# Layer 1 of a two-layer graph network: product, mark and mask 2048 wide, one PSUM buffer for turned pieces, five pieces turned by TensorE and three by DMA

## The chip, the cores and the metric

One core of one Trainium2 chip. The metric is the device time of the whole kernel in microseconds, as the median of several runs.

## The reference

8192 nodes with 256 features each (x) and a sparse weighted 8192 x 8192 matrix adj, about one entry in 256 of it non-zero. Layer 1 of the kernel is the attention layer:

```python
scores = x @ H_v                                  # one number per node
logits = where(adj != 0, adj * scores[None, :], lowest)
e = exp(logits - rowmax(logits)), zero where adj == 0
x = layernorm(x + (e / rowsum(e)) @ x)
```

The second layer adds the identity to adj, normalises it by the root of its row sums on both sides, multiplies it by x @ W.T, applies relu, adds x and normalises again. It needs the row sums of adj, which layer 1 collects on its way.

## The kernel before

Layer 1 (`attention_layer`) works on 64 blocks of 128 rows. A block is 128 x 8192 f32, in a ring of three slots (`logits`, SLOTS). A block has eight steps or pieces of 1024 columns (`GROUP`, `STEPS`), loaded by SP in four pairs of 2048. For every block:

- ScalarE sums a pair of adj (`sum_adj`, L339), 2048 wide, as soon as it is loaded.
- GpSimd multiplies a piece by the scores (`scale`, L304), 1024 wide. The product goes into the slot of the block after it, that is, the slot in which the block three earlier is just being used up. So it waits for that piece to have been turned.
- VectorE marks the zeros of a piece in the PSUM tensor `absent` (`mark`, L439), then adds mark and product and takes the row maximum (`mask`, L447, with a small memset ahead of it, L446). The mask frees the product's slot for the next load. Behind the last piece comes `finish_max` (L454 to L460), which gives the bias of the exponential.
- ScalarE takes the exponential (`exponentiate`, L347), 2048 wide.
- The weights must be turned (transposed) to be the stationary operand, and are split into a high and a low f16 part. Even pieces are turned by TensorE: eight transposes into PSUM (`turn`, L548), high part copied from PSUM by ScalarE (`high_from_psum`, L362), low part by VectorE (`low_from_psum`, L465). There are two PSUM buffers `turned`, so a turn waits for the low part of the piece two before. Odd pieces: ScalarE makes the high part as a row copy (`high_row`, L355), GpSimd the low part (L313), and SP turns both with two DMA transposes (L255).
- TensorE multiplies each of the eight tiles of a piece by the high and low halves of x (L570, L573) into `acc`. High and low parts lie in a ring of four places (`wT_hi`, `wT_lo`).
- A tail of small VectorE operations for the block before (`finish_block`, L476 to L502, placed by `TAIL`) and a store of y by SP. SP waits for the landing of that store at each block's end (L280).

Nothing is scheduled at run time. Each engine runs the same hardware loop, ten rounds of six blocks (`periods`), and goes through the steps k = 0 to 7 of a period in the order in which its `period` function is written. The constants `..._AHEAD` say how many steps ahead of the matmuls an operation stands: at step k the engine does the operation for piece (k + AHEAD) modulo 8 of this or a later block. In VectorE's period the order within a step is mark, tail, low part, mask, tail. In ScalarE's it is copy from PSUM, row copy, sum, exponential. In TensorE's it is turn, then matmuls. In GpSimd's it is scaling, then low part. Semaphores tie the engines together, and each engine waits in its own order, so all that is written behind a waiting instruction waits too.

## Time and profile before

| | |
|---|---|
| median of three runs | 3378.21 us (3371.32 to 3378.74) |
| the profiled execution's own time | 3380.82 us |
| its span | 3379.0 us |
| granted TensorE clock, mean | 0.988 |
| busy: TensorE, VectorE, ScalarE, GpSimd | 91%, 74%, 63%, 52% of the span |

The shares of the whole span mix two layers: GpSimd works only in layer 1, which takes the first 1870 us. They must be read by stage. A timeline row gives start, duration, engine and line of an instruction. Instructions of one engine overlap a little at their ends, so the distance between two starts, not the duration, is what one costs in a full stretch.

### The profile page before, as it was taken

The page shows a single profiled execution, that of the slowest core. Times are in us where ns is not written, and L with a number is a line of the kernel's source. Part 1 is how long each engine was busy: PE and PEld are TensorE (multiplying, and loading weights), DVE is VectorE, ACT ScalarE, POOL GpSimd, SP SyncE. Part 2 cuts the span into 40 slices and gives each one's busy share as a digit, 9 for nine tenths or more (in the row PEclk, how much of TensorE's full clock was granted, in tenths as well). Part 3 has the DMA queues.
Part 4 walks back from the last instruction along what each step waited for, and adds up shares of the span by engine and source line. Part 5 has one row for each costly group of instructions (what it writes and reads, how often), then busy time and mean ns, then how long its engine had stood idle before and what let it go on. Part 6 is the DMA issues. An engine that isn't in the chain of part 4 may idle for free. (4 is left out here: it accounts for less than half of the span.)

```text
span 3379.0 us, 51915 instructions
## 1 busy us (share of the span) xinstructions
PE 3084.8 (91%) x16900; PEld 2260.5 (67%) x16900; DVE 2497.2 (74%) x4639; ACT 2136.5 (63%) x2273; POOL 1741.4 (52%) x774
## 2 busy tenths in 40 slices
PE   0898989898889998989899799999999999999998
PEld 0555555555555555655566688888888888888886
DVE  7999989899999998999997765555555555555554
ACT  5888888788888787888886443343343444443333
POOL 4999999999999999999997000000000000000000
PEclk9999999999999999999999899999999999999999
DMA  6899999899999999999997765555555555555553
GB/s 238 223 243 230 246 230 243 222 247 230 248 227 248 225 248 222 246 238 243 235 238 170 268 213 198 189 198 191 205 190 199 197 190 198 184 190 191 196 194 111
DMA packets 667782, 730.09 MB, mean 216 GB/s; under 512 B 551856, under 2 KB 601456, under 8 KB 601456
## 3 DMA queue, kind: packets, MB, share of 16 engines
q1 hardware_dynamic: 667504, 726.54, 75.4%
q8 instruction: 155, 2.54, 0.3%
q14 instruction: 123, 1.01, 0.1%
HBM read 575.28 MB, written 16.94 MB: 175 GB/s over the span
## 5 line engine op out<-in xcount | busy, mean ns | idle before, releaser
L570 PE MATMUL acc<-x_parts,wT_hi 128*128 128x512 f16 x4096 | 1371.4, 384 | 173.9 <-DMA wT_lo<-logits 152.7
L304 POOL TENSOR_TENSOR logits<-logits,scores 128x1024 f32<-128x1024 f32 x512 | 1215.1, 2398 | 93.8 <-ACT logits L339 71.0
L573 PE MATMUL acc<-x_parts,wT_lo 128*128 128x256 f16 x4096 | 1127.8, 275 | 0.0
L846 DVE TENSOR_TENSOR edges_lo<-edges,edges_hi 128x1024 fp32r<-128x1024 f32 x512 | 627.4, 1226 | 665.4 <-ACT edges_hi L770 664.7
L770 ACT ACTIVATE edges_hi<-edges 128x1024 fp32r<-128x1024 f32 x512 | 542.8, 1061 | 869.3 <-PE a_acc L971 845.9
L570 PEld LDWEIGHTS acc<-x_parts,wT_hi 128*128 128x128 f16 x4096 | 404.6, 99 | 669.8 <-DMA wT_lo<-logits 179.6
L965 PE MATMUL a_acc<-edges_hi,support 128*128 128x512 f32 x2048 | 802.4, 392 | 18.2 <-DVE support L838 18.2
L971 PE MATMUL a_acc<-edges_hi,support 128*128 128x512 f32 x2048 | 797.8, 390 | 0.0
L968 PE MATMUL a_acc<-edges_lo,support 128*128 128x512 f32 x2048 | 797.5, 389 | 0.0
L439 DVE TENSOR_SCALAR absent<-logits 128x1024 f32<-128x1024 f32 x512 | 626.7, 1224 | 45.7 <-issue 31.1
L339 ACT ACTIVATE logits<-logits 128x2048 f32<-128x2048 f32 x256 | 488.4, 1908 | 270.5 <-DMA logits<-in_adj 269.7
L447 DVE CUSTOM_DVE_ANT_0 logits<-logits,absent 128x1024 f32<-128x1024 f32 x512 | 623.8, 1218 | 0.8
L313 POOL TENSOR_TENSOR logits<-logits,high 128x1024 f16<-128x1024 f32 x256 | 550.3, 2150 | 16.2 <-ACT high L355 16.2
L347 ACT ACTIVATE logits<-logits,exp_bias 128x2048 f32<-128x2048 f32 x256 | 509.3, 1990 | 8.6 <-DVE exp_bias L460 8.6
L965 PEld LDWEIGHTS a_acc<-edges_hi,support 128*128 128x128 f32 x2048 | 385.0, 188 | 97.8 <-DVE support L838 18.6
L971 PEld LDWEIGHTS a_acc<-edges_hi,support 128*128 128x128 f32 x2048 | 384.9, 188 | 80.5
L968 PEld LDWEIGHTS a_acc<-edges_lo,support 128*128 128x128 f32 x2048 | 385.1, 188 | 79.4
L573 PEld LDWEIGHTS acc<-x_parts,wT_lo 128*128 128x128 f16 x4096 | 405.0, 99 | 48.7
L465 DVE TENSOR_TENSOR wT_lo<-turned,wT_hi 128x1024 f16<-128x1024 f32 x256 | 311.0, 1215 | 21.1 <-ACT wT_hi L362 21.1
L548 PE MATMUL turned<-ident,logits 128*128 128x128 f32 x2048 | 267.3, 274 | 50.8 <-ACT logits L347 50.8
L548 PEld LDWEIGHTS turned<-ident,logits 128*128 128x128 f32 x2048 | 233.0, 141 | 81.4 <-ACT logits L347 51.3
L362 ACT ACTIVATE wT_hi<-turned 128x1024 f16<-128x1024 f32 x256 | 257.0, 1004 | 32.2 <-PE turned L548 31.9
(79 smaller groups left out, 1192.4 us busy)
## 6 DMA issues: line engine op xcount, KB each, us to landing
logits<-in_adj SPq DMA_DIRECT2D x256, 1024.0 KB, 5.2
edges<-in_adj_turned SPq DMA_DIRECT2D x256, 1024.0 KB, 4.8
y_rows<-y SPq DMA_DIRECT2D x64, 130.0 KB, 4.9
y_in<-y_rows SPq DMA_DIRECT2D x16, 520.0 KB, 3.8
x_again<-y_rows SPq DMA_DIRECT2D x16, 520.0 KB, 4.5
logits<-in_x SPq DMA_DIRECT2D x4, 2048.0 KB, 17.3
y<-in_x SPq DMA_DIRECT2D x64, 128.0 KB, 5.0
out<-own SPq DMA_DIRECT2D x16, 512.0 KB, 3.2
```

The lines of the kernel that those rows point to most:

```text
L304: pool.tensor_tensor(chunk(o + 1, k), chunk(o, k), scores[:, k * GROUP:(k + 1) * GROUP], ALU.mult).then_inc(scaled, 1)
L313: pool.tensor_tensor(low_place(o, kk), chunk(o, kk), high_place(o, kk), ALU.subtract).then_inc(low_ready, 1)
L347: act.activation(chunk(off, k, 2), chunk(off, k, 2), ACT.Exp, bias=exp_bias[:, u:u + 1], accum_out=pair_exp_sum[:, u, k // 2:k // 2 + 1]). ...
L439: dve.tensor_scalar(absent[:, :], chunk(off, k), 0.0, MASKED, ALU.is_equal, ALU.mult).then_inc(marked, 1)
L447: dve.tensor_tensor_reduce(chunk(off, k), chunk(off + 1, k), absent[:, :], 1.0, 2 * MASKED, ALU.add, ALU.max, step_max[:, u, k:k + 1]).the ...
L570: pe.matmul(acc[off % 2][:, :], wT_hi[:, k % RING, tile], x_parts[:, j, :, :].rearrange("p a d -> p (a d)"), start=(j == 0), stop=(j == NB ...
L573: mm = pe.matmul(acc[off % 2][:, D:2 * D], wT_lo[:, k % RING, tile], x_parts[:, j, 0, :], start=False, stop=(j == NB - 1), skip_group_chec ...
L770: act.activation(high[:, k % RING, :], edges[:, c % PLACES, k % 2 * GROUP:(k % 2 + 1) * GROUP], ACT.Copy).then_inc(hi_ready, 1)
L846: dve.tensor_tensor(low[:, k % RING, :], edges[:, k // 2 % PLACES, k % 2 * GROUP:(k % 2 + 1) * GROUP], high[:, k % RING, :].bitcast(F32), ...
L965: pe.matmul(acc[t % 2][h][:, :], support[:, j, 0, half], high[:, k % RING, cols], start=(j == 0), stop=False, skip_group_check=True)
L968: pe.matmul(acc[t % 2][h][:, :], support[:, j, 0, half], low[:, k % RING, cols], start=False, stop=False, skip_group_check=True)
L971: mm = pe.matmul(acc[t % 2][h][:, :], support[:, j, 1, half], high[:, k % RING, cols], start=False, stop=(j == NB - 1), skip_group_check=True)
```

## The change

All of it is in `attention_layer`. Scaling, mark and mask work on pairs of pieces, 2048 columns, four times a block. `absent` grows to 2048 columns and takes the PSUM space of one of the two `turned` buffers, so a turn waits for the low part of the piece just before it. Pieces 0, 2, 4, 6 and 7 are turned by TensorE, pieces 1, 3 and 5 by DMA. The ring of four places becomes three places for TensorE's pieces and two for those of the DMA, and `high` has one buffer for each of pieces 1, 3 and 5. The distances change: row copies, low parts on GpSimd and DMA transposes stand one step earlier relative to the matmuls than before, as do low parts from PSUM. GpSimd now does its low part ahead of the scaling of the same step. A scaling waits for the last piece turned by TensorE up to its second piece, and for its second piece where that is turned by DMA.

```diff
...
-    EXP_AHEAD, HIGH_AHEAD, LOW_AHEAD, DMA_AHEAD, PE_AHEAD, PSUM_LOW_AHEAD = 6, 5, 4, 3, 3, 2
-    HIGHS = 3
+    EXP_AHEAD, HIGH_AHEAD, LOW_AHEAD, DMA_AHEAD, PE_AHEAD, PSUM_LOW_AHEAD = 6, 6, 5, 4, 3, 3
+    BY_PE, BY_DMA = [0, 2, 4, 6, 7], [1, 3, 5]
+    PE_PLACES, DMA_PLACES = 3, 2
...
-        high = sb("high", [P, HIGHS, GROUP], F16)
-        wT_hi = sb("wT_hi", [P, RING, GROUP], F16)
-        wT_lo = sb("wT_lo", [P, RING, GROUP], F16)
+        high = sb("high", [P, len(BY_DMA), GROUP], F16)
+        dma_hi = sb("dma_hi", [P, DMA_PLACES, GROUP], F16)
+        dma_lo = sb("dma_lo", [P, DMA_PLACES, GROUP], F16)
+        pe_hi = sb("pe_hi", [P, PE_PLACES, GROUP], F16)
+        pe_lo = sb("pe_lo", [P, PE_PLACES, GROUP], F16)
         y = sb("y", [P, SLOTS, ROW], F32)
-        step_max = sb("step_max", [P, SLOTS, STEPS], F32)
+        pair_max = sb("pair_max", [P, SLOTS, PAIRS], F32)
...
-        turned = [ctx.enter_context(nc.psum_tensor(f"turned{i}", [P, GROUP], F32)) for i in range(2)]
+        turned = ctx.enter_context(nc.psum_tensor("turned", [P, GROUP], F32))
         acc = [ctx.enter_context(nc.psum_tensor(f"acc{i}", [P, 2 * D], F32)) for i in range(2)]
-        absent = ctx.enter_context(nc.psum_tensor("absent", [P, GROUP], F32))
+        absent = ctx.enter_context(nc.psum_tensor("absent", [P, 2 * GROUP], F32))
...
-        dma_turned = [sem(f"dma_turned{i}") for i in range(RING)]
+        dma_turned = [sem(f"dma_turned{i}") for i in range(DMA_PLACES)]
...
+        def dma_piece(r, off, k):
+
+            return len(BY_DMA) * number(r, off) + BY_DMA.index(k)
+
+        def pe_piece(r, off, k):
+
+            return len(BY_PE) * number(r, off) + BY_PE.index(k)
+
+        def dma_place(off, k):
+
+            return dma_piece(0, off, k) % DMA_PLACES
+
+        def pe_place(off, k):
+
+            return pe_piece(0, off, k) % PE_PLACES
+
+        def await_place(eng, r, off, k, kinds, places):
+
+            i = kinds.index(k) - places
+            back, i = divmod(i, len(kinds))
+            if not static_below(r, number(r, off) + back, 0):
+                eng.wait_ge(multiplied, STEPS * number(r, off + back) + kinds[i] + 1)
+                return True
+            return False
+
         def await_dma_turned(eng, r, off, k):
 
-            eng.wait_ge(dma_turned[k % RING], 32 * (2 * number(r, off) + k // RING + 1))
+            rounds = UNROLL * len(BY_DMA) // DMA_PLACES * r + dma_piece(0, off, k) // DMA_PLACES
+            eng.wait_ge(dma_turned[dma_place(off, k)], 32 * (rounds + 1))
...
-            return high[:, (PAIRS * off + k // 2) % HIGHS, :]
+            return high[:, BY_DMA.index(k), :]
...
             def turn(r, off, k):
-                sp.wait_ge(low_ready, PAIRS * number(r, off) + k // 2 + 1)
+                sp.wait_ge(low_ready, dma_piece(r, off, k) + 1)
                 sp.sem_inc(carried, 1)
-                g = STEPS * number(r, off) + k
-                if not static_below(r, g, RING):
-                    sp.wait_ge(multiplied, g - RING + 1)
+                if await_place(sp, r, off, k, BY_DMA, DMA_PLACES):
                     sp.sem_inc(carried, 1)
-                for to, of in ((wT_hi, high_place(off, k)), (wT_lo, low_place(off, k))):
-                    sp.dma_start_transpose(to[:, k % RING, :].rearrange("p (t i) -> p t i", i=P), of
-                                           ).then_inc(dma_turned[k % RING], 16)
+                u = dma_place(off, k)
+                for to, of in ((dma_hi, high_place(off, k)), (dma_lo, low_place(off, k))):
+                    sp.dma_start_transpose(to[:, u, :].rearrange("p (t i) -> p t i", i=P), of
+                                           ).then_inc(dma_turned[u], 16)
 
             def period(r, off, t):
...
-                    if there and kk % 2 == 1:
+                    if there and kk in BY_DMA:
...
-                        sp.wait_ge(masked, STEPS * number(r, o - 1) + kk + 2)
+                        sp.wait_ge(masked, PAIRS * number(r, o - 1) + kk // 2 + 1)
...
-                if t == -2 and k % 2 == 0:
+                if t == -2:
...
-                elif k % 2 == 0:
-                    pool.wait_ge(pe_turned, PAIRS * number(r, off) + k // 2 + 1)
                 else:
-                    await_dma_turned(pool, r, off, k)
+                    last = max(i for i in BY_PE if i <= k + 1)
+                    pool.wait_ge(pe_turned, pe_piece(r, off, last) + 1)
+                    if k + 1 in BY_DMA:
+                        await_dma_turned(pool, r, off, k + 1)
                 pool.wait_ge(adj_summed, PAIRS * number(r, o) + k // 2 + 1)
-                pool.tensor_tensor(chunk(o + 1, k), chunk(o, k), scores[:, k * GROUP:(k + 1) * GROUP],
-                                   ALU.mult).then_inc(scaled, 1)
+                pool.tensor_tensor(chunk(o + 1, k, 2), chunk(o, k, 2),
+                                   scores[:, k * GROUP:(k + 2) * GROUP], ALU.mult).then_inc(scaled, 1)
 
             def period(r, off, t):
                 for k in range(STEPS):
-                    scale(r, off, t, k)
                     o, there, kk = ahead(off, t, k, LOW_AHEAD)
-                    if there and kk % 2 == 1:
-                        pool.wait_ge(high_ready, PAIRS * number(r, o) + kk // 2 + 1)
+                    if there and kk in BY_DMA:
+                        pool.wait_ge(high_ready, dma_piece(r, o, kk) + 1)
...
+                    if k % 2 == 0:
+                        scale(r, off, t, k)
...
             def high_row(r, off, k):
-                if not static_below(r, PAIRS * number(r, off) + k // 2, HIGHS):
-
-                    await_dma_turned(act, r, off + (k - 2 * HIGHS) // STEPS, (k - 2 * HIGHS) % STEPS)
+                if not static_below(r, number(r, off), 1):
+
+                    await_dma_turned(act, r, off - 1, k)
...
             def high_from_psum(r, off, k):
-                g = STEPS * number(r, off) + k
-                act.wait_ge(pe_turned, PAIRS * number(r, off) + k // 2 + 1)
-                if not static_below(r, g, RING):
-                    act.wait_ge(multiplied, g - RING + 1)
-                act.activation(wT_hi[:, k % RING, :], turned[k // 2 % 2][:, :],
-                               ACT.Copy).then_inc(hi_ready, 1)
+                act.wait_ge(pe_turned, pe_piece(r, off, k) + 1)
+                await_place(act, r, off, k, BY_PE, PE_PLACES)
+                act.activation(pe_hi[:, pe_place(off, k), :], turned[:, :], ACT.Copy).then_inc(hi_ready, 1)
 
             def period(r, off, t):
...
-                    if there and kk % 2 == 0:
+                    if there and kk in BY_PE:
...
-                    if there and kk % 2 == 1:
+                    if there and kk in BY_DMA:
...
             def mark(r, off, k):
-                g = STEPS * number(r, off) + k
-                if k % 2 == 0:
-                    dve.wait_ge(adj_summed, PAIRS * number(r, off) + k // 2 + 1)
-                if not static_below(r, g, 1):
-                    dve.wait_ge(masked, g)
-                dve.tensor_scalar(absent[:, :], chunk(off, k), 0.0, MASKED, ALU.is_equal, ALU.mult
+                m = PAIRS * number(r, off) + k // 2
+                dve.wait_ge(adj_summed, m + 1)
+                if not static_below(r, m, 1):
+                    dve.wait_ge(masked, m)
+                dve.tensor_scalar(absent[:, :], chunk(off, k, 2), 0.0, MASKED, ALU.is_equal, ALU.mult
...
             def mask(r, off, k):
-                u, g = off % SLOTS, STEPS * number(r, off) + k
-                dve.wait_ge(marked, g + 1)
-                dve.wait_ge(scaled, g + 1)
-                dve.memset(carrier[:, k:k + 1], 0.0)
-                dve.tensor_tensor_reduce(chunk(off, k), chunk(off + 1, k), absent[:, :], 1.0, 2 * MASKED,
-                                         ALU.add, ALU.max,
-                                         step_max[:, u, k:k + 1]).then_inc(masked, 1)
+                u, m = off % SLOTS, PAIRS * number(r, off) + k // 2
+                dve.wait_ge(marked, m + 1)
+                dve.wait_ge(scaled, m + 1)
+                dve.memset(carrier[:, k // 2:k // 2 + 1], 0.0)
+                dve.tensor_tensor_reduce(chunk(off, k, 2), chunk(off + 1, k, 2), absent[:, :], 1.0,
+                                         2 * MASKED, ALU.add, ALU.max,
+                                         pair_max[:, u, k // 2:k // 2 + 1]).then_inc(masked, 1)
 
             def finish_max(r, off):
                 u, b = off % SLOTS, number(r, off)
-                dve.wait_ge(masked, STEPS * b + STEPS)
-                dve.tensor_reduce(row_max[:, u:u + 1], step_max[:, u, :], AX_X,
+                dve.wait_ge(masked, PAIRS * b + PAIRS)
+                dve.tensor_reduce(row_max[:, u:u + 1], pair_max[:, u, :], AX_X,
...
             def low_from_psum(r, off, k):
-                dve.wait_ge(hi_ready, PAIRS * number(r, off) + k // 2 + 1)
-                dve.tensor_tensor(wT_lo[:, k % RING, :], turned[k // 2 % 2][:, :],
-                                  wT_hi[:, k % RING, :], ALU.subtract).then_inc(lo_ready, 1)
+                dve.wait_ge(hi_ready, pe_piece(r, off, k) + 1)
+                u = pe_place(off, k)
+                dve.tensor_tensor(pe_lo[:, u, :], turned[:, :], pe_hi[:, u, :],
+                                  ALU.subtract).then_inc(lo_ready, 1)
...
-                    if there:
+                    if there and kk % 2 == 0:
...
-                    if low and kl % 2 == 0:
+                    if low and kl in BY_PE:
                         low_from_psum(r, oo, kl)
-                    if there:
+                    if there and kk % 2 == 0:
                         mask(r, o, kk)
-                        if kk == STEPS - 1:
+                        if kk == STEPS - 2:
...
             def turn(r, off, k):
-                m = PAIRS * number(r, off) + k // 2
-                pe.wait_ge(exp_done, m + 1)
-                if not static_below(r, m, 2):
-                    pe.wait_ge(lo_ready, m - 1)
+                pe.wait_ge(exp_done, PAIRS * number(r, off) + k // 2 + 1)
+                if not static_below(r, pe_piece(r, off, k), 1):
+                    pe.wait_ge(lo_ready, pe_piece(r, off, k))
...
-                    mm = pe.transpose(turned[k // 2 % 2][:, i * P:(i + 1) * P],
+                    mm = pe.transpose(turned[:, i * P:(i + 1) * P],
...
-                    if there and kk % 2 == 0:
+                    if there and kk in BY_PE:
...
-                    if k % 2 == 0:
-                        pe.wait_ge(lo_ready, PAIRS * number(r, off) + k // 2 + 1)
+                    if k in BY_PE:
+                        pe.wait_ge(lo_ready, pe_piece(r, off, k) + 1)
+                        hi, lo = pe_hi[:, pe_place(off, k), :], pe_lo[:, pe_place(off, k), :]
...
+                        hi, lo = dma_hi[:, dma_place(off, k), :], dma_lo[:, dma_place(off, k), :]
...
-                        pe.matmul(acc[off % 2][:, :], wT_hi[:, k % RING, tile],
+                        pe.matmul(acc[off % 2][:, :], hi[:, tile],
...
-                        mm = pe.matmul(acc[off % 2][:, D:2 * D], wT_lo[:, k % RING, tile],
+                        mm = pe.matmul(acc[off % 2][:, D:2 * D], lo[:, tile],
```

## Rows read from the trace of the kernel before

**Rows 1.** The page, costliest groups: GpSimd's two kinds of work.
```profile
L304 POOL TENSOR_TENSOR logits<-logits,scores 128x1024 f32<-128x1024 f32 x512 | 1215.1, 2398 | 93.8 <-ACT logits L339 71.0
L313 POOL TENSOR_TENSOR logits<-logits,high 128x1024 f16<-128x1024 f32 x256 | 550.3, 2150 | 16.2 <-ACT high L355 16.2
```

**Rows 2.** Windows table: layer's stretch, a quiet block, last blocks, a loop turn.
```profile
core 0: us, PE busy (x) PEld busy (x) DVE busy (x) ACT busy (x) POOL busy (x), PEclk, DMA share, GB/s
139.50:1867.20 1727.70, 1559.95 (x9981) 999.45 (x9979) 1569.12 (x3193) 1427.91 (x1474) 1650.63 (x734) 0.98 0.93 233
854.46:881.45 26.99, 25.74 (x169) 16.59 (x167) 25.66 (x52) 24.24 (x26) 26.99 (x13) 1.00 0.95 237
1824.83:1849.12 24.29, 24.29 (x162) 16.01 (x161) 7.00 (x16) 15.79 (x17) 9.03 (x5) 1.00 0.68 119
...
624.00:651.00 27.00, 19.58 (x118) 12.11 (x119) 19.45 (x42) 15.90 (x18) 20.12 (x10) 0.87 0.77 182
```

**Rows 3.** Timeline of GpSimd, one round: start us, us, engine line.
```profile
853.87 4.70 POOL L304 TENSOR_TENSOR logits<-logits,scores 128x1024 f32<-128x1024 f32 x2
858.54 2.13 POOL L313 TENSOR_TENSOR logits<-logits,high 128x1024 f16<-128x1024 f32 x1
860.63 4.68 POOL L304 TENSOR_TENSOR logits<-logits,scores 128x1024 f32<-128x1024 f32 x2
```

**Rows 4.** Timeline of VectorE in the same quiet block.
```profile
856.38 0.06 DVE L446 MEMSET carrier<- 128x1 f32 x1 [0.24 <-POOL logits L304]
...
857.56 0.16 DVE L479 RECIPROCAL exp_inv<-exp_sum 128x1 f32<-128x1 f32 x1
...
857.69 1.22 DVE L439 TENSOR_SCALAR absent<-logits 128x1024 f32<-128x1024 f32 x1
858.82 1.21 DVE L465 TENSOR_TENSOR wT_lo<-turned,wT_hi 128x1024 f16<-128x1024 f32 x1
859.96 1.22 DVE L447 CUSTOM_DVE_ANT_0 logits<-logits,absent 128x1024 f32<-128x1024 f32 x1
...
861.10 0.21 DVE L483 TENSOR_SCALAR factor<-exp_inv,present 128x1 f32<-128x1 f32 x1
861.28 1.23 DVE L439 TENSOR_SCALAR absent<-logits 128x1024 f32<-128x1024 f32 x1
...
864.32 0.48 DVE L491 SCALAR_TENSOR_TENSOR y<-acc,factor,y 128x256 f32<-128x256 f32 x1
864.71 1.22 DVE L439 TENSOR_SCALAR absent<-logits 128x1024 f32<-128x1024 f32 x1
```

**Rows 5.** Timeline of all engines in the last blocks, GpSimd no longer scaling.
```profile
1828.77 1.04 PE L548 MATMUL turned<-ident,logits 128*128 128x128 f32 x8
...
1829.64 0.38 PE L570 MATMUL acc<-x_parts,wT_hi 128*128 128x512 f16 x1
...
1829.84 1.02 ACT L362 ACTIVATE wT_hi<-turned 128x1024 f16<-128x1024 f32 x1 [2.12 <-PE turned L548]
...
1830.76 1.05 ACT L355 ACTIVATE high<-logits 128x1024 f16<-128x1024 f32 x1
1830.90 1.22 DVE L465 TENSOR_TENSOR wT_lo<-turned,wT_hi 128x1024 f16<-128x1024 f32 x1 [3.69 <-ACT wT_hi L362]
...
1831.89 2.13 POOL L313 TENSOR_TENSOR logits<-logits,high 128x1024 f16<-128x1024 f32 x1 [3.93 <-ACT high L355]
...
1834.84 1.04 PE L548 MATMUL turned<-ident,logits 128*128 128x128 f32 x8
```

**Rows 6.** Waits of VectorE and ScalarE, layer 1: us in total, times, longest.
```profile
DVE absent L439 <- issue: 31.1, 19, 3.9
...
ACT logits L339 <- DMA logits<-in_adj: 260.1, 140, 6.8
```

**Rows 7.** VectorE on 256 elements, second layer: timeline row, then the page's group.
```profile
1881.51 1.38 DVE L831 TENSOR_SCALAR y_in<-y_in,gain_in 128x256 f32<-128x256 f32 x4
...
L831 DVE TENSOR_SCALAR y_in<-y_in,gain_in 128x256 f32<-128x256 f32 x64 | 22.1, 409 | 0.6
```

More of the change, by code:

```diff
@@ L101, in attention_layer @@
         factor = sb("factor", [P, SLOTS], F32)
-        carrier = sb("carrier", [P, STEPS], F32)
+        carrier = sb("carrier", [P, PAIRS], F32)
         tail_carrier = sb("tail_carrier", [P, 1], F32)
@@ L108, in attention_layer @@
         x_all = logits[:, 1:3, :].rearrange("p a (t d) -> p (a t) d", d=D)
-        early = wT_lo[:, :, :].rearrange("p a j -> p (a j)").bitcast(F32)
+        early = dma_lo[:, :, :].rearrange("p a j -> p (a j)").bitcast(F32)
         h_row = early[:, 0:D]
```

## The prediction

> **What bounds the kernel now.** I read the summary by engine, then the grouped instructions, then the windows table, then the timelines of GpSimd, VectorE and the layer's end. Layer 1 (the attention layer, 64 blocks of 128 rows) is the part that changes. It ends near 1869 us; the 1510 us behind it are the second layer, which the diff does not touch. The first tail operation of a block comes at 139.5 us for the first block and at 1867.2 us for the last [rows 2]: 1727.7 us for 63 steps from block to block, 27.42 us each.
>
> In an undisturbed block GpSimd is busy for all of 26.99 us, VectorE for 25.66, TensorE for 25.74, which includes the overlap of its last matmuls [rows 2]. GpSimd repeats two scalings and one low part: 4.67 us from the start of the two to the low part, 2.09 from there to the next two [rows 3]. Four such rounds make 27.0 us. So a quiet block is bound by GpSimd, which waits for nobody; the others have slack. Three more facts come from rows. With GpSimd done, the last 1.8 blocks run at 24.29 us, which is what TensorE needs for a block of four turned pieces [rows 2, 5]. The 61.2 blocks before it would take 61.2 x 27.0 = 1652 us, 1727.7 - 43.7 = 1684 us were measured, so some 31 us are disturbances. They sit at the ten turns of the hardware loop (one per six blocks): the window 624:651 has GpSimd busy for only 20.12 us of 27 and a granted clock of 0.87 [rows 2], and there VectorE stands still for "issue", up to 3.9 us [rows 6]. That is 3 us lost per turn.
>
> **The change part by part.**
>
> Scaling 2048 wide: 8 scalings become 4. Two of 1024 take 4.70 us as a pair [rows 3]. What one start costs on GpSimd the rows bound only: nothing at least, 0.1 us at most (duration over start-to-start distance is 0.04, and a scaling is 2.4 us long [rows 1]). I take 0.04: 4.62 from start to start, 4.66 long. The Trainium skill (GPSIMD Engine Reference, "Elementwise — side-by-side cycle accounting") states 4497 ns for a two-input f32 operation of 2048 elements; with it the sum below would be 0.3 us lower. The low parts on GpSimd fall from four to three, 2.1 us each. GpSimd then needs 4 x 4.62 + 3 x 2.1 = 24.8 us per block. Its own bound falls by 2.2 us.
>
> Mark and mask 2048 wide: VectorE starts a 1024-wide mark and the next operation 1.13 to 1.14 us apart, a mask with its small memset 1.18 [rows 4]. Four operations of 256 elements start 0.324 apart ((1.38 - 0.409) / 3, [rows 7] and its mean), so 1024 more elements cost (1.14 - 0.324) / 768 x 1024 = 1.09 us: 2.23 for a mark or a mask, 2.27 with the memset. Bounds are 1.00 and 1.14 for that step. The Trainium skill (VectorE: DVE Perf Modes, "The TRN2 errata") says that an operation pays a fixed cost once whatever its size, and that large tiles amortize it; by the 151 cycles it gives for an addition (0.157 us) each operation saved would be worth three times my 0.05. VectorE gains 8 x 0.05 = 0.4 us and about 0.5 us of small waits between mask and next mark, and takes one more low part from PSUM, 1.14 [rows 4]. It needs 4 x 4.46 + 5 x 1.14 + 2.4 for the small operations = 25.9 us.
>
> A fifth piece turned by TensorE: one turn takes 0.87 us until the next matmul (1828.77 to 1829.64 [rows 5]), so TensorE needs 24.29 + 0.87 = 25.16. ScalarE swaps one 1.05 us row copy for one 1.02 us copy from PSUM: nothing. DMA transposes fall from 8 to 6 a block; the DMA share was 0.95 in the quiet block [rows 2]. Loads should arrive earlier, but ScalarE's 260 us of waiting for them [rows 6] mostly costs nothing now, so I count nothing.
>
> By engines alone the block would fall to 25.9 us. But all engines work in a written order, and three edits lengthen a path that runs through four of them. **The closed path.** I take the order of the loops with the new distances. TensorE's turn of the next block's piece 0 waits, because there is one PSUM buffer, for VectorE's low part of piece 7. ScalarE copies piece 0 from PSUM and only behind it makes the row copy of piece 3. GpSimd's low part of piece 3 waits for that copy, and behind it in its order stand: scaling 6+7, low part 5, scaling 0+1. VectorE's mask of 0+1 needs this whole scaling, and behind the mask stand two small tail operations, mark 2+3, a tail operation, low part 6, mask 2+3, a tail operation, and low part 7, where the path closes, one block later. The sum:
> - VectorE: mask 2.27, tail 0.13 + 0.07 + 0.18, mark 2.23, tail 0.39, low 1.14, mask 2.23, tail 0.39, low 1.23 = 10.26 [rows 4] (the 0.07 is a wait between the two tail operations, as from ScalarE to GpSimd).
> - to TensorE 0.08 (no row; the gaps of [rows 5] are 0.04 to 0.08). Turn start to copy start 1.07, copy to row copy 0.92, row copy to GpSimd's start 1.13 [rows 5].
> - GpSimd: 2.10 + 4.62 + 2.10 + 4.66 [rows 3], and 0.10 to VectorE (about 0.1 from the end of the first scaling of 853.87 to the memset at 856.38 [rows 3, 4]).
>
> Together 27.04 us. No engine is full at that pace, and the block takes what it takes now. With all uncertain terms low (three VectorE steps by 0.09, GpSimd by 0.06 each for two, 0.05 in gaps) it is 26.6, with all high 27.25.
>
> What is on no path: GpSimd's scaling 4+5 waits for DMA piece 5, issued after the matmuls of piece 1; by the sums above it lands 3 us before it is needed. The three `high` buffers, the two DMA places and the three TensorE places are free before their turn comes. The load of the third pair is issued behind the wait for the y store on SP and lands about 1 us before ScalarE reads it; a late one is covered for 3.8 us more, since ScalarE then stands waiting for TensorE's turn 7 anyway. Without that cover, the delay enters at the copy of piece 7.
>
> Loop turns: VectorE's stop of up to 3.9 us now meets 1.1 us of slack instead of 1.3, SP's stop delays piece 5 and the third load as now. I keep 3 us per turn; bounds are 1 and 6 (20 us less, 30 more). Start: the first row maximum waits for one mask of 2.27 instead of 1.18, +1.1. End: 1.8 blocks bound by TensorE, 1.8 x 0.87 = +1.6.
>
> The sum: 61.2 x 0.04 = +2.4, +1.1, +1.6 = +5.1 on the profiled execution's 3380.8 us: 3386. That execution lies 2.6 us above the median of 3378.2, so for the median I say 3383 us.
>
> **Rivals.**
> - Faster, the next path: if the first path is open somewhere (my low ends together with a start cost of GpSimd near the page's), the next closed one binds. It differs between turn 0 and low part 5: two steps of matmuls (5.20 from 1829.64 to 1834.84 [rows 5]) and turn 2. It sums to 10.26 + 0.08 + 0.87 + 5.20 + 1.07 + 0.92 + 1.13 + 2.10 + 4.66 + 0.10 = 26.39: 61.2 x -0.61 = -37, so 3343 us. For it: it rests on fewer GpSimd starts. Against it: every link of the first path is a wait that the code states.
> - Faster, no path: VectorE alone at 25.9 binds, -67: 3313 us. It would need slack in both paths, and I find none.
> - Slower: TensorE now idles 1.6 us ahead of turn 7 in every block and then has 0.27 us of slack until turn 0, which is on the path. If its granted clock falls there, the matmuls of step 4 at 1.2 GHz instead of 2.4 lie on the path. The stage shows 0.98 on average [rows 2], so 4% of it, 1.08 us per block, at the lower level. If all of that falls between turn 7 and turn 0, half of it is added: 0.54 x 61.2 = +33, so 3416 us. It decides once a fall costs more than the 0.27 us. For it: the falls of now come behind waits of TensorE, and the new wait stands right ahead of the critical step. Against it: TensorE idles less in all (1.9 us instead of 2.7). The Trainium skill (TensorE: Matmul & The Clock Gate, "A second HAM failure mode: psum-queue depth-cycling") describes a clock that swings where bursts are cut by small pauses, which is this rival.
>
> **How the numbers follow.** The forecast, 3383 us with its own range 3362 to 3400, gets 0.45. The next path gets 0.18, no path 0.07, the slower rival 0.30. A measurement of this kernel tells about 0.3%, 10 us, from no change. Of the forecast's 0.45, 0.05 lie below that bound and 0.10 above it, so faster 0.30, same 0.30, slower 0.40. The range runs from below the next path (3343) to above the slower rival (3416) with the loop turns' uncertainty: 3335 to 3425.
>
> **What would show it.** Right: a quiet block near 27.0 us, and GpSimd no longer full but waiting 1 to 2 us for ScalarE's row copy ahead of one low part in three; VectorE waiting for GpSimd at two masks; TensorE waiting for VectorE ahead of turn 7. Wrong: a quiet block of 26.4 with GpSimd waiting ahead of low part 5 only; or 25.9 with VectorE full; or blocks well over 27 behind rows of slow matmuls, or behind ScalarE waiting for loads, which would mean that the DMA terms were mis-sized.

## The result and the profile after

The changed kernel takes 3357.06 us (median of four runs, 3355.95 to 3358.38) against 3376.22 us for the kernel before (four runs). The ratio is 0.9939 with a 95% interval of 0.9923 to 0.9955: faster by 0.6%. I had forecast 3383 us, no gain. The time lies within the range of 3335 to 3425, but the sign of the change was missed.

The page of the changed kernel, its span and the groups that answer to [rows 1] and to the marks and masks:

```profile
span 3354.0 us, 51435 instructions
L333 POOL TENSOR_TENSOR logits<-logits,scores 128x2048 f32<-128x2048 f32 x256 | 1176.0, 4607 | 59.0 <-ACT logits L369 58.9
L465 DVE TENSOR_SCALAR absent<-logits 128x2048 f32<-128x2048 f32 x256 | 586.5, 2291 | 26.9 <-issue 26.3
L473 DVE CUSTOM_DVE_ANT_0 logits<-logits,absent 128x2048 f32<-128x2048 f32 x256 | 584.9, 2285 | 0.2
L341 POOL TENSOR_TENSOR logits<-logits,high 128x1024 f16<-128x1024 f32 x192 | 411.5, 2143 | 185.8 <-ACT high L385 185.8
```

GpSimd is the engine that changed its part: it was never idle in a quiet block, and now it stands still for 186 us in all ahead of its low parts, waiting for ScalarE's row copy.

The windows table of the changed kernel answers to [rows 2]: the layer between the first and the last tail operation, one quiet block, and one block with a turn of the loop in it.

```profile
142.80:1843.50 1700.70, 1601.91 (x10492) 1048.67 (x10490) 1589.12 (x2284) 1440.33 (x1475) 1487.95 (x428) 1.00 0.80 217
851.97:878.86 26.89, 25.61 (x170) 16.80 (x169) 25.95 (x39) 23.45 (x25) 24.44 (x8) 1.00 0.82 233
768.91:798.20 29.29, 26.24 (x172) 16.78 (x169) 25.93 (x39) 24.12 (x25) 25.09 (x8) 1.00 0.82 206
```

A quiet block takes 26.89 us, and no engine is full in it: TensorE 25.61, VectorE 25.95, GpSimd 24.44. Of the 60 steps from block to block ahead of the layer's last three, 50 lie within 0.06 us of 26.89, nine hold a turn of the loop and take 29.3 to 29.6 us, and one takes 28.1. The kernel before was less even.

The gain can be split by the start of the first tail operation on `y` of each block:

| | before | after | difference |
|---|---|---|---|
| first block's tail operation | 139.5 | 142.8 | +3.3 |
| 60 steps, at the quiet pace of 27.0 and 26.885 | 1620.0 | 1613.1 | -6.9 |
| 60 steps, what is left | 44.6 | 23.5 | -21.1 |
| last three steps | 63.1 | 64.1 | +1.0 |
| from there to the end | 1511.8 | 1510.5 | -1.3 |
| span | 3379.0 | 3354.0 | -25.0 |

So the larger part of the gain, 21.1 us, does not lie in the pace of a quiet block. It lies in the blocks that are longer than that. The hardware loop has nine turns between its ten rounds, not ten as I wrote. Of the 44.6 us that were left before, 26.2 lie in the nine blocks with a turn, 13.7 in the nine blocks right behind one and 4.7 in the other 42. After the change it is 22.5, 1.2 and -0.2. So the blocks with a turn lost only 3.7 us, those right behind a turn 12.5, and the others 4.9.

The closed path of the prediction can be read off the timeline of the changed kernel, here in order of time over one block and a half, engines mixed:

```profile
829.22 1.22 DVE L492 TENSOR_TENSOR pe_lo<-turned,pe_hi 128x1024 f16<-128x1024 f32 x1
...
830.49 1.09 PE L574 MATMUL turned<-ident,logits 128*128 128x128 f32 x8
...
831.70 1.02 ACT L390 ACTIVATE pe_hi<-turned 128x1024 f16<-128x1024 f32 x1 [0.74 <-PE turned L574]
...
832.62 1.05 ACT L385 ACTIVATE high<-logits 128x1024 f16<-128x1024 f32 x1
...
833.74 2.14 POOL L341 TENSOR_TENSOR logits<-logits,high 128x1024 f16<-128x1024 f32 x1 [2.02 <-ACT high L385]
...
835.84 4.56 POOL L333 TENSOR_TENSOR logits<-logits,scores 128x2048 f32<-128x2048 f32 x1
...
840.36 2.14 POOL L341 TENSOR_TENSOR logits<-logits,high 128x1024 f16<-128x1024 f32 x1
...
842.46 9.07 POOL L333 TENSOR_TENSOR logits<-logits,scores 128x2048 f32<-128x2048 f32 x2
...
847.15 0.06 DVE L472 MEMSET carrier<- 128x1 f32 x1 [0.39 <-POOL logits L333]
...
849.76 2.29 DVE L465 TENSOR_SCALAR absent<-logits 128x2048 f32<-128x2048 f32 x1
...
852.36 1.22 DVE L492 TENSOR_TENSOR pe_lo<-turned,pe_hi 128x1024 f16<-128x1024 f32 x1
...
856.10 1.22 DVE L492 TENSOR_TENSOR pe_lo<-turned,pe_hi 128x1024 f16<-128x1024 f32 x1
```

From the low part of piece 7 at 829.22 to the next one at 856.10 are 26.88 us. With the rows of VectorE that are left out here, each row starts right behind the one that releases it. Link by link, from start to start: low part to turn 1.27, turn to copy 1.21, copy to row copy 0.92, to GpSimd 1.12, low 2.10, scaling 6+7 4.52, low 2.10, scaling 0+1 until the mask's memset 4.69, VectorE's chain 8.95. GpSimd waits 2.02 us at the start of its part of the path: it has the time, and it stands on the path all the same.

### The profile page after: what moved, and what is told of

It reads as the page before. It is cut to its first block and busy times, and to the rows that moved or that the text cites. A ratio compares the mean times of both kernels' runs of the same rounds, so it can differ in the third digit from the quotient of the medians.

```text
span 3354.0 us, 51435 instructions
## 1 busy us (share of the span) xinstructions
PE 3125.5 (93%) x17412; PEld 2309.1 (69%) x17412; DVE 2519.2 (75%) x3679; ACT 2147.8 (64%) x2273; POOL 1576.0 (47%) x454
## 5 line engine op out<-in xcount | busy, mean ns | idle before, releaser
L333 POOL TENSOR_TENSOR logits<-logits,scores 128x2048 f32<-128x2048 f32 x256 | 1176.0, 4607 | 59.0 <-ACT logits L369 58.9
L598 PE MATMUL acc<-x_parts,pe_hi 128*128 128x512 f16 x2560 | 849.1, 380 | 12.1 <-issue 12.1
L601 PE MATMUL acc<-x_parts,pe_lo 128*128 128x256 f16 x2560 | 699.0, 273 | 0.0
L465 DVE TENSOR_SCALAR absent<-logits 128x2048 f32<-128x2048 f32 x256 | 586.5, 2291 | 26.9 <-issue 26.3
L473 DVE CUSTOM_DVE_ANT_0 logits<-logits,absent 128x2048 f32<-128x2048 f32 x256 | 584.9, 2285 | 0.2
L598 PE MATMUL acc<-x_parts,dma_hi 128*128 128x512 f16 x1536 | 509.6, 379 | 0.0
L341 POOL TENSOR_TENSOR logits<-logits,high 128x1024 f16<-128x1024 f32 x192 | 411.5, 2143 | 185.8 <-ACT high L385 185.8
L390 ACT ACTIVATE pe_hi<-turned 128x1024 f16<-128x1024 f32 x320 | 327.4, 1023 | 257.5 <-PE turned L574 257.5
L598 PEld LDWEIGHTS acc<-x_parts,pe_hi 128*128 128x128 f16 x2560 | 251.0, 98 | 302.8 <-issue 18.0
L601 PE MATMUL acc<-x_parts,dma_lo 128*128 128x256 f16 x1536 | 418.7, 273 | 0.0
```

The lines of the kernel that those rows point to most:

```text
L333: pool.tensor_tensor(chunk(o + 1, k, 2), chunk(o, k, 2), scores[:, k * GROUP:(k + 2) * GROUP], ALU.mult).then_inc(scaled, 1)
L465: dve.tensor_scalar(absent[:, :], chunk(off, k, 2), 0.0, MASKED, ALU.is_equal, ALU.mult).then_inc(marked, 1)
L473: dve.tensor_tensor_reduce(chunk(off, k, 2), chunk(off + 1, k, 2), absent[:, :], 1.0, 2 * MASKED, ALU.add, ALU.max, pair_max[:, u, k // 2: ...
L598: pe.matmul(acc[off % 2][:, :], hi[:, tile], x_parts[:, j, :, :].rearrange("p a d -> p (a d)"), start=(j == 0), stop=(j == NB - 1), skip_g ...
L601: mm = pe.matmul(acc[off % 2][:, D:2 * D], lo[:, tile], x_parts[:, j, 0, :], start=False, stop=(j == NB - 1), skip_group_check=True)
```

## The experiments

Blocks are read as the distance between the same tail operation of two blocks, times are medians.

**Row copy first.** One edit in ScalarE's `period`:

```diff
+                    o, there, kk = ahead(off, t, k, HIGH_AHEAD)
+                    if there and kk in BY_DMA:
+                        high_row(r, o, kk)
                     o, there, kk = ahead(off, t, k, PE_AHEAD)
                     if there and kk in BY_PE:
                         high_from_psum(r, o, kk)
-                    o, there, kk = ahead(off, t, k, HIGH_AHEAD)
-                    if there and kk in BY_DMA:
-                        high_row(r, o, kk)
```

> The changed kernel with one edit: in a step, ScalarE makes the row copy (for a DMA piece) ahead of the copy from PSUM. Theory A (the closed path VectorE low part 7, turn 0, copy 0, row copy 3, GpSimd low 3, scaling 6+7, low 5, scaling 0+1, mask 0+1 sets the quiet block of 26.89 us): the row copy no longer waits for a turn, both closed paths of the prediction open, VectorE binds at 25.9 to 26.1 us a block, 60 x -0.9 = -54, so about 3303 us. Rival B (the single PSUM buffer alone, turn - copy - low part in VectorE's order, without GpSimd, sets the block): still 26.89 us and 3357 us.

3304.62 us, ratio 0.9785 (0.9768 to 0.9801) to the kernel before. The windows table of this run, a quiet block and the turn behind it:

```profile
881.90:907.86 25.96, 25.61 (x170) 16.80 (x168) 25.87 (x39) 23.56 (x25) 24.46 (x8) 1.00 0.84 233
907.86:936.67 28.81, 27.13 (x177) 17.31 (x174) 25.83 (x38) 24.94 (x25) 25.81 (x9) 1.00 0.77 220
```

25.96 us, and VectorE is busy for 25.87 of them. Exchanging two instructions on an engine with 3 us of slack gave 0.93 us per block. No work was taken away: the time was the wait. This shows that the pace hung on the row copy's place behind the copy from PSUM, and refutes the rival that the single PSUM buffer alone sets the pace. The exchange opens both closed paths of the prediction at once; which of the two was the pace, the next run tells.

**Scaling of 1024.** The changed kernel with the scalings cut back:

```diff
-                pool.tensor_tensor(chunk(o + 1, k, 2), chunk(o, k, 2),
-                                   scores[:, k * GROUP:(k + 2) * GROUP], ALU.mult).then_inc(scaled, 1)
+                for h in (0, 1):
+                    ins = pool.tensor_tensor(chunk(o + 1, k + h), chunk(o, k + h),
+                                             scores[:, (k + h) * GROUP:(k + h + 1) * GROUP], ALU.mult)
+                ins.then_inc(scaled, 1)
```

> The changed kernel with each scaling cut back into two of 1024 columns (mask still waits for both). Theory A: one start of a scaling costs 0.14 us on GpSimd (4.66 for two against 4.52 for one) and two of the four scalings lie on the closed path: quiet block 26.89 + 0.28 = 27.17 us, time +17, about 3374 us, although GpSimd waits 2.4 us in every block. Rival B (GpSimd is not on the path): its waits shrink, the block stays 26.89 us, 3357 us.

3377.97 us, 21 more than the changed kernel. A quiet block in the windows table:

```profile
889.07:916.24 27.17, 25.62 (x170) 16.80 (x168) 25.96 (x39) 23.46 (x25) 25.01 (x12) 1.00 0.83 221
```

27.17 us as expected to the last digit: 0.28 = 2 x 0.14, though four scalings were cut. Only the two on the path count; the other closed path holds one scaling and would have given 0.14. The time rose by 21 us where 60 x 0.28 is 17; the rest is at the turns, where the block behind one now takes 28.6 us in seven cases. Without the wide scaling nothing is left of the gain of the whole change: ratio 0.9998 (0.9989 to 1.0008) to the kernel before.

**Mark and mask of 1024**, in the changed kernel, two halves one after the other for each:

```diff
-                dve.tensor_scalar(absent[:, :], chunk(off, k, 2), 0.0, MASKED, ALU.is_equal, ALU.mult
-                                  ).then_inc(marked, 1)
+                for h in (0, 1):
+                    ins = dve.tensor_scalar(absent[:, h * GROUP:(h + 1) * GROUP], chunk(off, k + h), 0.0,
+                                            MASKED, ALU.is_equal, ALU.mult)
+                ins.then_inc(marked, 1)
...
-                dve.memset(carrier[:, k // 2:k // 2 + 1], 0.0)
+                for h in (0, 1):
+                    dve.memset(carrier[:, k + h:k + h + 1], 0.0)
...
```

> The changed kernel with each mark and each mask cut back into two of 1024. On the closed path lie two masks and one mark: + 0.07 (1.18 + 1.14 against 2.25), + 0.05, + 0.10 = 0.2 us, block 27.1 us, + 13, about 3370 us. Rival (the closed path does not run through VectorE's marks and masks, and VectorE has slack of 0.9 us): 26.89 us, 3357 us.

3378.65 us, ratio 1.0001 (0.9992 to 1.0011) to the kernel before. A quiet block:

```profile
861.74:888.83 27.09, 25.58 (x169) 16.79 (x168) 26.42 (x55) 23.43 (x25) 24.39 (x8) 1.00 0.81 227
```

27.10 us, 0.21 more, as the three operations on the path cost. The time rose by 22 us instead of 13; 60 x 0.21 is 13, and the rest is at the turns, where five of the blocks behind a turn take 28.4 us. VectorE's busy time rose by 0.47, more than twice what the block lost. This run and the one before it each give back the whole gain, so their shares can't be added.

**Scaling first.** The changed kernel with GpSimd's order of before:

```diff
                 for k in range(STEPS):
+                    if k % 2 == 0:
+                        scale(r, off, t, k)
                     o, there, kk = ahead(off, t, k, LOW_AHEAD)
...
-                    if k % 2 == 0:
-                        scale(r, off, t, k)
```

> The changed kernel with GpSimd's scaling ahead of its low part in a step, as it was before the change. Theory A: scaling 6+7 and 0+1 no longer stand behind low parts 3 and 5, so the closed path opens at another link than in the run with the row copy first; the DMA pieces come one scaling later. Block 25.9 to 26.4 us, time 3303 to 3330 us. Rival B: 26.89 us, 3357 us. If the DMA pieces come too late: TensorE waits for them and the block is 26.9 or longer.

3412.28 us: neither theory had it slower. My expectation was wrong. The timeline of GpSimd, ScalarE and TensorE in this run says why the quiet block did not get shorter:

```profile
881.08 1.09 PE L574 MATMUL turned<-ident,logits 128*128 128x128 f32 x8 [0.33 <-DVE pe_lo L492]
...
882.29 1.02 ACT L390 ACTIVATE pe_hi<-turned 128x1024 f16<-128x1024 f32 x1 [0.99 <-PE turned L574]
883.21 1.05 ACT L385 ACTIVATE high<-logits 128x1024 f16<-128x1024 f32 x1
884.15 1.90 ACT L369 ACTIVATE logits<-logits 128x2048 f32<-128x2048 f32 x1
...
886.22 4.56 POOL L333 TENSOR_TENSOR logits<-logits,scores 128x2048 f32<-128x2048 f32 x1 [0.92 <-ACT logits L369]
```

Scaling 6+7 no longer waits for the row copy, but for the sum of pair 6+7, which stands behind the same copy of piece 0. The path closes by another door. It goes on through low part 3, scaling 0+1, low part 5, which now stands ahead of scaling 2+3, and the mask of 2+3 at 904.12. From low part 7 at 879.81: 1.27 + 1.21 + 1.86 + 2.07 + 4.52 + 2.10 + 11.28 to that mask. This block itself ends late, as ScalarE waits 2.12 us for a load. In the block before it, mask and low part 7 are 2.65 us apart (877.16 to 879.81), and with that the path is 26.96 us; 26.95 is the pace of the quiet blocks. Neither my prediction nor this expectation had listed this second link. It accounts for 4 of the 55 us by which the run is slower than the changed kernel. Another 28 lie in the blocks with a turn (32.5 us instead of 29.4), the rest in other long blocks. What goes with them: counted from low part 7, the transposes on SP come 3 to 8 us later than in the changed kernel and the loads behind them 4 to 7, and ScalarE waits 113 us for loads instead of 11. That this lateness is their cause was not tested.

**Scaling first, row copy and sum first.** As above, and on ScalarE both ahead of the copy from PSUM.

> GpSimd's scaling ahead of its low part, as in the run that came out slower, and on ScalarE both the row copy and the sum ahead of the copy from PSUM. Theory (that run stayed at 26.95 us because scaling 6+7 then waited for the sum of 6+7, which stands behind the copy of piece 0 just as the row copy does): now open, VectorE binds at 25.96 us a block; turns still dear because the DMA pieces come a scaling later; about 3310 to 3325 us. Rival (the scaling-first order itself is slow, by late DMA pieces): 26.9 us a block, 3400 us or more.

3552.30 us, ratio 1.0513 (1.0496 to 1.0531), far from the 3310 to 3325 that I expected. The waits of layer 1 from 139 to 1800 us (us in total, times, longest):

```profile
POOL logits L333 <- ACT logits L369: 291.0, 90, 6.8
...
DVE pe_lo L492 <- ACT pe_hi L390: 213.0, 134, 3.7
ACT logits L369 <- DMA logits<-in_adj: 196.7, 55, 7.5
```

A sum waits for a load. Put ahead of the copy from PSUM, a late load now holds up the copy, VectorE's low part and the next turn. No block is quiet any more (28 to 32 us, those with a turn 31.5 to 35.6). That the loads are late because they stand behind the later transposes on SP fits the rows, but I did not test it alone; why these blocks are as long as they are stays open.

**Twelve blocks to a round**, in both kernels, to price the turns:

```diff
-    UNROLL = 6
+    UNROLL = 12
...
-            return 2 * r + off // SLOTS + 1
+            return UNROLL // SLOTS * r + off // SLOTS + 1
...
-            with eng.Fori(0, 10) as r:
+            with eng.Fori(0, 5) as r:
```

> The changed kernel with twelve blocks to a round of the hardware loop instead of six, five turns instead of ten. If a turn costs what the steps from block to block show (about 29.3 against 26.89 us, 2.4 us): -12, about 3345 us, with plain blocks at 26.89. If the long blocks come from something that recurs every six blocks whatever the loop (a rival): no change, 3357 us.

> The kernel before the change with twelve blocks to a round of the loop, five turns instead of ten. Its 60 steps from block to block hold 44.6 us more than 60 x 27.0, 4.5 us for each turn. If all of that hangs on the turns: -22, about 3355 us, so the changed kernel's gain at the turns is gone by half and the ratio of the two with twelve blocks is about 3345 to 3355. Rival (the excess in the blocks behind a turn comes from DMA crowding at any place): less than half of it goes, 3368 us or more.

Changed kernel: 3345.11 us, -12.0, so 2.4 us per turn. Kernel before: 3361.68 us against 3380.11 in the same series, -18.4, so 3.7 us per turn (both have five turns fewer, four instead of nine). In the trace, what its 60 steps hold above 60 x 27.0 falls from 44.6 to 28.4 us, which is 3.2 per turn; executions of this kernel differ by more than that. So 29 to 33 of the 44.6 us go with the number of turns. The rest stays whatever their number, in steps of 27.4 to 28.5 us. With four turns the two kernels still differ by 16.6 us instead of 19.2. So of the 21.1 us only 7 to 12 go with the number of turns (nine times 3.2 to 3.7, less nine times 2.4), and 9 to 14 are long blocks of the kernel before that fewer turns do not remove.

**What makes a turn dear.** First the timelines at a turn. In the kernel before, SP and GpSimd:

```profile
1126.52 2.07 SPq L244 DMA_DIRECT2D y_rows<-y  x1
...
1126.68 2.12 POOL L313 TENSOR_TENSOR logits<-logits,high 128x1024 f16<-128x1024 f32 x1
...
1136.00 1.28 SPq L255 DMA_TRANSPOSE wT_hi<-high  x1
...
1140.62 2.35 POOL L304 TENSOR_TENSOR logits<-logits,scores 128x1024 f32<-128x1024 f32 x1 [2.76 <-DMA wT_lo<-logits]
```

In the changed one, SP and VectorE:

```profile
782.94 0.35 SPq L273 DMA_DIRECT2D y_rows<-y  x1
789.68 0.36 SPq L248 DMA_DIRECT2D logits<-in_adj  x1
...
790.02 2.29 DVE L465 TENSOR_SCALAR absent<-logits 128x2048 f32<-128x2048 f32 x1 [2.82 <-issue]
```

SP waits for its y store to land, goes round the loop and comes back 9.5 and 6.7 us after the store. In the kernel before, the first thing then due is the transposes of piece 3, whose low part GpSimd had ready at 1128.80, 7.2 us earlier, and which GpSimd needs for scaling 3; it waited 2.76 us, and as it was full, all of it counted. In the changed kernel a load comes first, which has time. What counts there, as I read it, is VectorE's own stop.

SP does not stand still at the turns alone. It waits for the store in every block, and far longer in the kernel before than in the changed one (layer 1, us in total, times, longest):

```profile
SPq L280 <- DMA y_rows<-y: 293.1, 63, 7.8
SPq L308 <- DMA y_rows<-y: 101.9, 63, 2.9
```

A store takes 4.9 us from issue to landing before and 2.0 after, and no run looked at why. The prediction had no term for it.

Three runs tested parts of this. The kernel before with the wait for the store half a block later:

```diff
                 for k in range(STEPS):
+                    if k == 4 and does(t, -2):
+                        sp.wait_ge(y_stored, 16 * number(r, off - 1))
+                        sp.sem_inc(y_free, 1)
...
-                if does(t, -1):
+                if t == NB:
                     sp.wait_ge(y_stored, 16 * number(r, off))
-                    sp.sem_inc(y_free, 1)
```

> The kernel before the change; SP waits for the landing of a y store half a block later instead of at the block's end, so that it no longer stands behind the store when it comes to the turn of the loop. Theory (a turn costs 4.5 us there because SP comes 3 us too late to the transposes of piece 3, and GpSimd, full, waits for them): the quiet block stays 27.0, the excess per turn falls from 4.5 to 1 to 2 us, -25 to -35, about 3348 us. Rival (SP's lateness is not what counts, or its own stop at the turn is the whole of it): 3378 us.

3350.81 us against 3378.55, ratio 0.9922 (0.9899 to 0.9945). SP's timeline at a turn:

```profile
1110.17 1.14 SPq L244 DMA_DIRECT2D y_rows<-y  x1
1117.23 1.27 SPq L255 DMA_TRANSPOSE wT_hi<-high  x1
```

7.1 us instead of 9.5 from the store to the transposes. Quiet blocks keep 27.0 us. The 60 steps hold 17.3 us more than 60 x 27.0 instead of 44.6, that is 1.9 per turn, and GpSimd waits for no transposes at the one shown. Over the layer its waits for transposes and for ScalarE's sums fell like this, kernel before first:

```profile
POOL logits L304 <- ACT logits L339: 23.1, 26, 1.9
POOL logits L304 <- DMA wT_lo<-logits: 22.2, 9, 3.7
...
POOL logits L306 <- ACT logits L341: 11.7, 12, 1.8
POOL logits L306 <- DMA wT_lo<-logits: 6.1, 5, 1.5
```

The edit moves the wait in all blocks, not only at the turns. The blocks with a turn hardly changed (25.5 us above the quiet pace instead of 26.2). Those right behind one fell from +13.7 to -6.8, and the others from +4.7 to -1.4. So SP's wait for the store made most of the excess in the blocks behind a turn and in the stray ones, and moving this one wait in the kernel before gives more (28 us) than the whole change.

The changed kernel with more traffic:

```diff
+                    if k == 3 and does(t, 0):
+                        sp.dma_start(extra[bass.ds(number(r, off) * P, P), :],
+                                     adj[bass.ds(number(r, off) * P, P), 0:GROUP]).then_inc(extra_done, 16)
```

> The changed kernel with a 512 KB copy from DRAM to DRAM added in each block, so that the DMA engines are about as busy as before the change (0.93 instead of 0.80). It computes nothing. If turns cost less after the change because of the lighter DMA load: quiet block still 26.89, turns from 2.4 to about 4.5, +20, about 3377 us. If it is the distances and the slack of the engines: turns stay near 2.4 to 3 us, 3357 to 3363 us.

3356.53 us, no change. The windows table of this run, the layer and a part of it:

```profile
139.00:1800.00 1661.00, 1565.69 (x10236) 1024.30 (x10234) 1579.89 (x2255) 1426.19 (x1460) 1485.81 (x427) 1.00 0.89 240
800.00:950.00 150.00, 142.74 (x936) 93.35 (x934) 144.87 (x207) 131.90 (x135) 136.35 (x41) 1.00 0.94 251
```

The share of the DMA engines is 0.89 over the layer (139 to 1800 us), 0.94 in the part, against 0.80 without the copy; it did not quite reach the 0.93 of before. Two thirds of the relief taken back changed nothing, so the two transposes fewer per block are hardly what made the turns cheap.

The kernel before with the new distances only:

```diff
-    EXP_AHEAD, HIGH_AHEAD, LOW_AHEAD, DMA_AHEAD, PE_AHEAD, PSUM_LOW_AHEAD = 6, 5, 4, 3, 3, 2
+    EXP_AHEAD, HIGH_AHEAD, LOW_AHEAD, DMA_AHEAD, PE_AHEAD, PSUM_LOW_AHEAD = 6, 6, 5, 4, 3, 2
```

> The kernel before the change with only the distances of the change for the DMA pieces: row copy, low part on GpSimd and DMA transposes one step earlier. Widths, buffers and the split of four and four stay. Theory T1 (the turns cost less after the change because the DMA pieces have a step more of cover while SP stands still): quiet block still 27.0 us (GpSimd full), excess per turn from 4.5 to about 2.5, -20, about 3358 us. Theory T2 (they cost less because no engine but VectorE is full and the DMA engines are less busy): excess stays 4 to 5, 3378 us.

3411.12 us, ratio 1.0088 (1.0070 to 1.0106): slower, with 3.5 to 6 us at the turns and many steps of 29 us besides. This does not settle T1: with a ring of four places a transpose one step earlier waits for matmuls that have only just ended, so the run changed the places' cover as well. It shows that the distances alone, with the old ring, do not make the turns cheap. That the new rings are what they need was not tested. So which of the edits took the excess out of the changed kernel is read from the timelines and not shown by a run.

**The wide scaling alone**, in the kernel before:

```diff
-                elif k % 2 == 0:
-                    pool.wait_ge(pe_turned, PAIRS * number(r, off) + k // 2 + 1)
                 else:
-                    await_dma_turned(pool, r, off, k)
+                    pool.wait_ge(pe_turned, PAIRS * number(r, off) + k // 2 + 1)
+                    await_dma_turned(pool, r, off, k + 1)
...
+                pool.tensor_tensor(chunk(o + 1, k, 2), chunk(o, k, 2),
+                                   scores[:, k * GROUP:(k + 2) * GROUP], ALU.mult).then_inc(scaled, 2)
...
+                    if k % 2 == 0:
+                        scale(r, off, t, k)
```

> The kernel before the change with only the scaling widened to 2048 (mark and mask stay 1024, two PSUM buffers, four pieces turned by DMA). GpSimd then needs 4 x 4.52 + 4 x 2.10 = 26.5 us a block instead of 27.0. If it stays the bound: 26.5, with the same turns 3348 us. Rival (a scaling now needs the DMA piece of its second half 2.3 us earlier and masks wait for whole pairs, so a path through the DMA takes over): 27.0 or more, 3378 us or slower.

3433.38 us, ratio 1.0163 (1.0137 to 1.0190). GpSimd at a turn:

```profile
833.09 4.52 POOL L303 TENSOR_TENSOR logits<-logits,scores 128x2048 f32<-128x2048 f32 x1 [7.26 <-DMA wT_lo<-logits]
837.57 2.16 POOL L313 TENSOR_TENSOR logits<-logits,high 128x1024 f16<-128x1024 f32 x1
```

The rival was right: less work on the full engine, and a slower kernel, as a pair needs its DMA piece earlier. Most blocks take 27.3 to 28.5 us and GpSimd waits 129 us for DMA pieces in all. In the changed kernel the width is usable; whether the new distances, the fifth piece of TensorE or the split rings make it so was not tested one by one.

**The best of these.** The changed kernel with the row copy first and thirty blocks to a round.

> The changed kernel with the row copy first (25.96 us a block) and thirty blocks to a round of the loop, two turns instead of ten. A turn costs 28.8 - 25.96 = 2.8 us there: -23, about 3282 us. Rival (a longer loop body costs as much in fetching instructions): 3305 us or more, with stray long blocks.

3280.72 us, ratio 0.9711 (0.9689 to 0.9732) to the kernel before, 76 us faster than the changed one. The windows table of 28 blocks without a turn, and of the turn in the middle:

```profile
167.49:895.13 727.64, 716.95 (x4706) 470.19 (x4704) 724.03 (x1037) 659.90 (x673) 685.49 (x197) 1.00 0.88 233
895.13:924.00 28.87, 26.40 (x174) 17.11 (x172) 25.84 (x38) 24.29 (x25) 25.05 (x9) 1.00 0.79 213
```

VectorE is busy for 724.03 of 727.64 us there.

## Why the prediction was wrong, step by step

**What bounds the kernel before.** Right for quiet blocks. But "some 31 us are disturbances ... 3 us lost per turn" was mis-sized. I took the last 1.8 blocks out at 24.29 us. The last three steps took 63.1 us together, so 1664.6 us fall to 60 steps, and 44.6 us to the disturbances; with nine turns, 5.0 for each, of which 3.2 to 3.7 hang on the number of turns. The prices of [rows 2] were right; the division of the stretch was not.

**The scalings.** "I take 0.04" for the start of a scaling: it is about 0.14 (4.67 for two [rows 3] against 4.52 for one, and the run with 1024 wide scalings gives 0.28 for two). My upper end of 0.1 was too low as well. That term is 0.20 of the quiet block, 12 us over 60 blocks. With the measured one the prediction's sum is 26.84; 26.89 was measured, so the other misses nearly cancel. The price that the Trainium skill states (GPSIMD Engine Reference, "Elementwise — side-by-side cycle accounting"), 4497 ns for 2048 elements, is nearer to the 4.56 us of the trace than my 4.66.

**Mark and mask.** 2.21 and 2.25 where I had 2.23 and 2.27; the step cost 0.21 per block when undone. The 0.157 us for each operation of the Trainium skill (VectorE: DVE Perf Modes, "The TRN2 errata") is the difference between duration and elements: 2.29 us is (2048 + 151) / 0.96. But two operations in a row overlap, and a start saved is worth 1.14 + 1.14 - 2.20 = 0.08 us.

**The closed path.** Every link was found in the order predicted, with the waits of the last paragraph: GpSimd for the row copy, 2.02 and 0.44 us; VectorE for GpSimd at two masks, 0.48 and 0.39; TensorE for VectorE ahead of turn 7. The largest misses among its links are the turn (1.21 to the copy, where I had 1.07 from the layer's end; the turns of this trace that had not waited take 1.15 at the median) and the scalings. That no gain would come from the pace of a block was nearly right: 0.11 us per block, 7 us in all.

**The loop turns.** This is the step that failed. "I keep 3 us per turn" left the disturbances of the kernel before, which I had put at 31 us, as they were. They were 44.6 us before and are 23.5 after. These 21.1 us are more than two thirds of the 30 us between forecast and measurement; the pace of a block, mostly the scalings, makes 9. I had read VectorE's stop and the clock, and noted that SP's stop delays pieces "as now". It does not: the first instruction of SP behind the turn was a transpose for a full engine, and is now a load with slack, and SP waits a third as long for its stores in every block. That SP's wait was dear in the kernel before is shown by the run that moved it; which edit of the change made it cheap stays open. The bound "20 us less" was in the range, but I let the forecast stand on the unchanged value although three of the edits moved what stands at the turn. Long blocks away from the turns had no term of their own. The turn of now is VectorE's stop of 2.9 us (26.3 us in nine waits) less part of the 0.87 us that it waits in a quiet block; with VectorE full the price is 2.8.

**Start and end.** +3.3 and +1.0 against +1.1 and +1.6. The start was mis-sized; no run looked at it.

**Rivals.** The next path (26.39) did not bind, since the first did; where the row copy went first both opened, and "VectorE alone at 25.9 binds" came out as 25.96. The slower rival did not come: the granted clock in the layer rose from 0.98 to 1.00. The wait ahead of turn 7 is short and even. The falls of before came mostly behind long waits of TensorE, as in the stretch with the clock of 0.87 [rows 2]:

```profile
641.31 0.61 PE L570 MATMUL acc<-x_parts,wT_hi 128*128 128x512 f16 x1 [7.01 <-DMA wT_lo<-logits]
```

Such a matmul takes 0.38 us in a quiet block. As I read it the clock followed the long waits and was no rival of its own; no run changed it alone.

## What to carry to other kernels

When all engines run a written order, follow each wait round until it comes back to its start: the longest such round, not the fullest engine, is the pace, and an engine that waits 2 us per block can stand on it. Look at what each queue does right behind a loop's turn, and move waits for stores away from what a full engine needs. Before one link is opened, sum the path that is left, for a second wait behind the same instruction closes it again.

## What was not expected of the hardware

- A start costs GpSimd 0.14 us for a two-input f32 operation, while one operation more costs VectorE 0.08, as it overlaps the rest (2.29 us long, 2.20 from start to start).
- A loop body of thirty blocks ran as evenly as one of six: 28 blocks in 727.6 us, 25.99 each, with four stray steps of 26.2 to 26.4 in all 60. Eight turns fewer gave 23.9 us, 3.0 each; the length of the body cost nothing that I could see.
- The store of y landed 4.9 us after its issue in the kernel before and 2.0 us after it in the changed one, with the same 130 KB. In the changed kernel with more traffic it took 2.2 us, at a DMA share of 0.89. Why is open.
- Raising the share of the DMA engines from 0.80 to 0.89 cost nothing that the time shows in the changed kernel, where transposes and loads have cover.
